# Four-layer graph network: inverse deviations as a power on GpSimd instead of a root on ScalarE and a reciprocal on VectorE

**Profiler page.** The page is one execution under the profiler, slowest core; times in us unless marked ns, Lnnn a source line. Parts: engine busy times, 40 slices in busy tenths (PEclk is TensorE's granted clock), DMA queues, the critical chain, the costliest instruction groups (busy, mean ns, idle before and its releaser), DMA issues. The chain is left out here.

```text
span 2455.8 us, 51163 instructions
## 1 busy us (share of the span) xinstructions
PE 2066.8 (84%) x12429; PEld 1602.7 (65%) x12429; DVE 1930.8 (79%) x6246; ACT 1531.7 (62%) x4995; POOL 1477.2 (60%) x1755
## 2 busy tenths in 40 slices
PE   2998899888778749998777997567769999899995
PEld 2887777777656639996665996456646666555553
DVE  3656999999769977886775876587768888698885
ACT  0677667666669966775665886477734444355553
POOL 1777888888444545554785773222245666478886
PEclk9999999999889979998999998898879999899998
DMA  5666766666555544655786554344343333212221
GB/s 87 216 224 221 225 225 232 228 223 226 163 164 180 166 151 142 195 177 154 236 255 175 182 194 138 113 133 151 120 129 84 88 87 87 71 51 65 65 65 37
DMA packets 291547, 376.19 MB, mean 153 GB/s; under 512 B 59003, under 2 KB 142897, under 8 KB 291259
## 3 DMA queue, kind: packets, MB, share of 16 engines
q1 hardware_dynamic: 265658, 321.84, 41.5%
q0 software_dynamic: 25600, 51.09, 7.9%
HBM read 167.38 MB, written 206.80 MB: 152 GB/s over the span
## 5 line engine op out<-in xcount | busy, mean ns | idle before, releaser
L1956 DVE SCALAR_TENSOR_TENSOR phase_added<-phase_p_w,relation,phase_added 128x128 f32<-128x128 f32 x1200 | 344.6, 343 | 11.9 <-PE phase_p_w L1870 8.9
L1870 PE MATMUL phase_p_w<-w_rel,phase_rowsT 128*128 128x512 f32 (+1 forms) x600 | 260.3, 527 | 0.4 <-ACT phase_rowsT L1922 0.4
L382 PE MATMUL phase_p_h<-W2c,phase_g 128*128 128x128 f32 x1568 | 207.8, 289 | 59.0 <-ACT phase_g L335 45.0
L540 POOL TENSOR_TENSOR phase_o<-phase_y,phase_r 128x512 f32<-128x512 f32 x98 | 106.6, 1088 | 247.1 <-DVE phase_r L346 246.2
L382 PEld LDWEIGHTS phase_p_h<-W2c,phase_g 128*128 128x128 f32 x1568 | 197.0, 203 | 83.7 <-issue 81.3
L1870 PE MATMUL phase_p_w<-w_rel2c,phase_rowsT 128*128 128x512 f32 (+1 forms) x600 | 245.2, 527 | 0.4 <-ACT phase_rowsT L1922 0.4
L774 POOL DMA_INDIRECT phase_rows<-H,src_row x200 | 196.1, 980 | 57.8 <-issue 39.4
L774 POOL DMA_INDIRECT phase_rows<-X,src_row x200 | 191.0, 955 | 61.9 <-PE phase_p_T L1555 37.1
L320 ACT ACTIVATE phase_sq<-phase_y 128x512 f32<-128x512 f32 x294 | 181.6, 632 | 63.7 <-DVE phase_y L449 60.0
L389 PE MATMUL phase_p_g<-phase_x1T,W 128*128 128x512 f32 x392 | 203.0, 600 | 1.6 <-PEq L665 1.3
L341 DVE TENSOR_REDUCE phase_ss<-phase_sq 128x4 f32<-128x512 f32 x294 | 198.1, 674 | 1.9 <-PEq L909 0.7
(11 more groups left out here) (268 smaller groups left out, 6616.0 us busy)
## 6 DMA issues: line engine op xcount, KB each, us to landing
H<-phase_h SPq DMA_DIRECT2D x196, 256.0 KB, 4.3
X<-phase_x SPq DMA_DIRECT2D x196, 256.0 KB, 3.6
phase_same<-same_keys SPq DMA_DIRECT2D x175, 256.0 KB
phase_xT<-in_x_columns SPq DMA_DIRECT2D x98, 256.0 KB, 3.8
Z<-phase_x SPq DMA_DIRECT2D x98, 256.0 KB, 2.3
phase_x<-X SPq DMA_DIRECT2D x98, 256.0 KB, 3.6
out<-phase_o SPq DMA_DIRECT2D x98, 256.0 KB
H<-R SPq DMA_DIRECT2D x50, 256.0 KB, 2.5
```

Source lines behind the costliest of these rows:

```text
L382: last = self.nc.tensor.matmul(self.P["p_h2"][:, t, :], self.buf(f"g{k}", g)[:, t, :], self.W["W2c"][:, k, :], start=(k == 0), stop=(k == 1))
L1870: nc.tensor.matmul(p_w[(PARTS * (t % UNROLL) + n) % BANKS][:, 0:b - a, :], rowsT[v][:, :], w[:, a:b, :], start=True, stop=True).then_inc(s ...
L1956: nc.vector.scalar_tensor_tensor(out=added[v][r % 2][:, :], in0=p_w[(PARTS * (t % UNROLL) + n) % BANKS][:, r % RG, :], scalar=plane(D["rel ...
```

**Starting point.**

- median of 3 runs: 2455.85 us (2450.74 to 2456.22)
- span of the profiled execution: 2455.8 us
- mean granted TensorE clock of that execution, share of full speed: 0.949
- TensorE (PE) busy: 2066.8 us, 84%
- VectorE (DVE) busy: 1930.8 us, 79%
- ScalarE (ACT) busy: 1531.7 us, 62%
- GpSimd (POOL) busy: 1477.2 us, 60%

**Reference program.**

```python
def _layernorm(x, axis=-1, eps=1e-05):
    m = jnp.mean(x, axis=axis, keepdims=True)
    v = jnp.var(x, axis=axis, keepdims=True)
    return (x - m) / jnp.sqrt(v + eps)
...
    x = _layernorm(x + _L0_gnn_ref(x, src, dst, ...), axis=-1)
    x = _layernorm(x + _L1_gnn_ref(x, edge_index, ...), axis=-1)
    x = _layernorm(x + _L2_gnn_ref(x, edge_index, L2_gnn_W, L2_gnn_a_src, L2_gnn_a_dst), axis=-1)
    x = _layernorm(x + _L3_gnn_ref(x, node_vec, edge_weight, edge_attr_42, ...), axis=-1)
```

**Patch.** In `gat_rows` and in `LastLayers`, the inverse deviation is computed on GpSimd by raising to the power -0.5. In `gat_rows` VectorE adds the small constant to the variances (beside its copy of the moments), GpSimd raises them, and both results have two buffers that take turns. In `LastLayers` GpSimd scales the total and adds the constant, and then raises it. A constant tile `minus_half` [128 x 4] is set once. The first two layers and the fourth layer's rows keep the root and the reciprocal.

```diff
--- before.py
+++ after.py
@@ -167,7 +167,7 @@
     sb = mem.sb
     for name, shape in (("ident", [F, F]), ("eps", [F, 1]), ("eps_squared", [F, 1]), ("Wsc", [F, F]), ("W1", [F, 2 * F]), ("W2c", [F, 2, F]),
                         ("root1", [F, F]), ("root2c", [F, F]), ("b_W1", [F, 2]), ("b_root1", [F, 1]),
-                        ("bsc", [F, F]), ("b2c", [F, F]), ("b4c", [F, F]), ("one", [F, 1]), ("b_root1_rows", [F, F]),
+                        ("bsc", [F, F]), ("b2c", [F, F]), ("b4c", [F, F]), ("one", [F, 1]), ("minus_half", [F, UNROLL]), ("b_root1_rows", [F, F]),
                         ("Wq", [F, F]), ("Wkv", [F, 2, F]), ("bqk", [F, 2, F]), ("bv", [F, F]), ("Wgat_src", [F, F + GAT_HEADS]), ("w_dst", [F, GAT_HEADS])):
         W[name] = sb(name, shape)
 
@@ -206,6 +206,7 @@
             pool.memset(W["ident"][:, :], 0.0).then_inc(ident_done, 1)
             pool.memset(W["eps"][:, :], EPS)
             pool.memset(W["eps_squared"][:, :], EPS * EPS)
+            pool.memset(W["minus_half"][:, :], -0.5)
             pool.memset(W["one"][:, :], 1.0).then_inc(ident_done, 1)
             pool.wait_ge(ident_done, 2)
             pool.affine_select(out=W["ident"][:, :], in_=W["ident"][:, :], compare_op=ALU.not_equal, fill=1.0,
@@ -323,6 +324,16 @@
         self.made(act, src, g)
         self.left(act, dst, inverse, g)
         act.activation(self.buf(dst, g)[:, :], self.buf(src, g)[:, :], ACT.Sqrt, bias=self.W[bias][:, :], scale=scale).then_inc(self.S[dst], 1)
+
+    def spread(self, pool, dst, src, inverse, g):
+        self.made(pool, src, g)
+        self.left(pool, dst, inverse, g)
+        pool.tensor_scalar(self.buf(dst, g)[:, :], self.buf(src, g)[:, :], 1.0 / F, EPS, ALU.mult, ALU.add).then_inc(self.S[dst], 1)
+
+    def power(self, pool, dst, src, user, g):
+        self.made(pool, src, g)
+        self.left(pool, dst, user, g)
+        pool.tensor_tensor(self.buf(dst, g)[:, :], self.buf(src, g)[:, :], self.W["minus_half"][:, :], ALU.pow).then_inc(self.S[dst], 1)
 
     def read_out(self, act, dst, bank, user, g):
         self.made(act, bank, g)
@@ -474,7 +485,7 @@
     def __init__(self, nc, mem, io, W):
         super().__init__(nc, mem, io, W,
                          {"x3": 6, "x3T": 2, "hT": 2, "h": 3, "y4": 3, "sq4": 1, "o": 3},
-                         {"ss4": 2, "sd4": 2, "r4": 2}, ("p_x3T p_h", "p_hT p_y4"), {"h": "H", "o": "out"})
+                         {"ss4": 2, "v4": 2, "r4": 2}, ("p_x3T p_h", "p_hT p_y4"), {"h": "H", "o": "out"})
         self.biased = mem.sem("d_y4_biased")
 
     def sp(self, sp, s):
@@ -505,8 +516,6 @@
             self.transposes("p_x3T", "x3", g)
 
     def act(self, act, s):
-        if (g := self.group(s, 20)) is not None:
-            self.root(act, "sd4", "ss4", "r4", g, "eps", 1.0 / F)
         if (g := self.group(s, 18)) is not None:
             self.square(act, "sq4", "y4", "ss4", g)
         if (g := self.group(s, 15)) is not None:
@@ -519,10 +528,8 @@
             self.read_out(act, "x3T", "p_x3T", "p_hT", g)
 
     def dve(self, dve, s):
-        if (g := self.group(s, 21)) is not None:
-            self.inverse(dve, "r4", "sd4", "o", g)
         if (g := self.group(s, 19)) is not None:
-            self.total(dve, "ss4", "sq4", ("sd4",), g)
+            self.total(dve, "ss4", "sq4", ("v4",), g)
         if (g := self.group(s, 14)) is not None:
             self.made(dve, "p_y4", g)
             p = self.P["p_y4"]
@@ -538,6 +545,9 @@
             self.made(pool, "r4", g)
             self.left_by_store(pool, "o", g)
             pool.tensor_tensor(self.buf("o", g)[:, :, :], self.buf("y4", g)[:, :, :], over_rows(self.buf("r4", g)), ALU.mult).then_inc(self.S["o"], 1)
+        if (g := self.group(s, 20)) is not None:
+            self.spread(pool, "v4", "ss4", "r4", g)
+            self.power(pool, "r4", "v4", "o", g)
 
 
 def prepare_edges(nc, io, W, D):
@@ -1150,6 +1160,36 @@
             self.nc.vector.reciprocal(self.inverse[:, :], self.dev[:, :]).then_inc(s["inverse_dev_full"], 1)
 
 
+class PowerNorm(Norm):
+
+
+    def __init__(self, nc, m, W, s):
+        super().__init__(nc, m, W, s)
+        self.variance = [m.sb(f"norm_variance{u}", [F, UNROLL]) for u in range(2)]
+        self.powers = [m.sb(f"norm_powers{u}", [F, UNROLL]) for u in range(2)]
+
+    def keep(self, dve, t):
+        s, j = self.s, t // UNROLL
+        if t % UNROLL == UNROLL - 1:
+            dve.wait_ge(s["moments_full"], t + 1)
+            wait(dve, s["normal_full"], t - 2 * UNROLL + 1)
+            wait(dve, s["inverse_dev_full"], j - 1)
+            self.nc.vector.tensor_scalar(self.variance[j % 2][:, :], self.moments[:, :, 1:2].rearrange("p t a -> p (t a)"), EPS, None, ALU.add).then_inc(s["dev_full"], 1)
+            self.nc.vector.tensor_copy(self.kept[j % 2][:, :, :], self.moments[:, :, :]).then_inc(s["moments_kept"], 1)
+
+    def power(self, pool, j):
+        s = self.s
+        pool.wait_ge(s["dev_full"], j + 1)
+        wait(pool, s["normal_full"], UNROLL * (j - 1))
+        pool.tensor_tensor(self.powers[j % 2][:, :], self.variance[j % 2][:, :], self.W["minus_half"][:, :], ALU.pow).then_inc(s["inverse_dev_full"], 1)
+
+    def rows_of(self, dve, out, y, t):
+        s, u, j = self.s, t % UNROLL, t // UNROLL
+        dve.wait_ge(s["inverse_dev_full"], j + 1)
+        dve.wait_ge(s["moments_kept"], j + 1)
+        self.nc.vector.tensor_scalar(out, y, self.kept[j % 2][:, u, 0:1], self.powers[j % 2][:, u:u + 1], ALU.subtract, ALU.mult).then_inc(s["normal_full"], 1)
+
+
 CENTRED = "squares_full squares_added dev_full inverse_dev_full normal_full "
 
 
@@ -1644,7 +1684,7 @@
         p_sum, p_T, p_root = ([m.pb(f"{n}{u}", [F, 512]) for u in range(2)] for n in ("p_sum", "p_T", "p_root"))
         s = m.named(SUMS + NORM + "weighted joined inverse_full mean_full low_full grown_full high_full y_full stored x3_transposed x3T_full "
                     "root_multiplied root_full root_stored")
-        norm = Norm(nc, m, W, s)
+        norm = PowerNorm(nc, m, W, s)
         loads = TileLoads(nc, m, io, s, "summed")
         by_head = lambda a: a.rearrange("p t (h d) -> p t h d", h=H4)
         pass_of = lambda t: (t // UNROLL, t - UNROLL + 1, t + 1)
@@ -1662,6 +1702,8 @@
                                            plane(D["R"], t, 0, F).rearrange("p (h d) -> p h d", h=H4),
                                            plane(D["scores"], t, 0, H4).unsqueeze(2).to_broadcast([F, H4, F // H4]),
                                            ALU.mult).then_inc(s["weighted"], 1)
+                    if (j := last_of(k, 14)) is not None:
+                        norm.power(pool, j)
                 over_all_tiles(step, places, lambda i: beside.dense.pool(pool, i))
 
             @block.tensor
@@ -1712,8 +1754,6 @@
                         act.wait_ge(s["x3_transposed"], t + 1)
                         wait(act, s["root_multiplied"], t - 1)
                         act.copy(x3T[v][:, :], p_T[v][:, 0:F]).then_inc(s["x3T_full"], 1)
-                    if (t := at(k, 13)) is not None:
-                        norm.deviation(act, t)
                 over_all_tiles(step, places, lambda i: beside.dense.act(act, i))
 
             @block.vector
@@ -1723,7 +1763,6 @@
                         norm.keep(dve, t)
                     if (t := at(k, 17)) is not None:
                         y = plane(D["Y"], t, 0, F)
-                        norm.invert(dve, t)
                         norm.rows_of(dve, y, y, t)
                     if (t := at(k, 6)) is not None and t % UNROLL == UNROLL - 1:
                         j, a, b = pass_of(t)
```

**Forecast.** No engine was taken as full: in the third layer's rows ScalarE's table loads hold up engines running in lockstep. Some 40 us of VectorE's waits go, the earlier dense groups sum to about nothing, giving 2414 us, range 2394 to 2438.

**After the run.** Change in run time: +0.72%.

The changed kernel takes 2473.93 us (median of 4 runs, 2470.59 to 2474.45) against 2456.03 us before: a ratio of 1.0072, with a 95% interval of 1.0054 to 1.0090. It is slower by 0.7%, 18 us, where 42 us less were forecast.

A forecast was written before the change was run, and what follows sets the result against it.

The forecast's parts named there:

- the 47 table loads: Third layer's rows: ScalarE's 24 and 23 loads of 1283 ns, 60.3 us in all, should vanish with the roots gone.
- 43 us of VectorE's waits: Third layer's rows: VectorE stands 35.0 us before that layer's reciprocal and 8.0 before the dense one; gain taken as 40 us.
- bounded by VectorE: Third layer's rows: VectorE's 179 us stay but for small operations, so the stage can't lose much more than 50 us.
- the sum for the dense groups ahead of the third layer's rows: Earlier dense groups: small gain from shorter waits on ScalarE, small loss from later gathers, in sum about nothing.
- the price of the power: GpSimd's power over four elements: estimated at most half a microsecond, from 437 ns for 128 elements and 1088 for 512.
- GpSimd's share: GpSimd beside the gathers, 1200 to 1300 us: busy for 79.94 of 100 us; in the third layer's rows 60.19 of 230.
- The way to the other side: Dense groups: power takes GpSimd about 3 us, 98 of them hold up gathers, ending near 2480 us; chance of slower 0.05.

**Why the prediction was wrong.**

**The third layer's rows.** Forecast was that the 47 table loads vanish there, and with them 43 us of VectorE's waits, worth 40 us. That came: the changed kernel has no load in the stage (before there were 49, with two of the dense groups' roots), VectorE waits 4.2 us for the new powers, and the stage went from 242.2 to 205.7 us, 36.5 us less. It was also rightly bounded by VectorE, which at 180 us of the stage's 205.7 is now the busiest engine there. But the forecast priced the gain by VectorE's waits for the root, and most of it does not hang on them. With the loads put back by an unused root on ScalarE, for which nobody waits, TensorE stood for ScalarE's copies again, 54.9 us against 46.3 before, and 22.7 of the 36.5 us were gone. That VectorE's waits come from the same loads of 1283 ns each is argued; the other 13.8 us were not taken apart (TensorE's granted clock, 0.87 in this stage before, 0.92 after and 0.89 with the unused root, may have a share in them), so that the gain came near 40 us is in part luck.

The Trainium skill, ScalarE: Activation LUTs, section What ACT_TABLE_LOAD costs, gives about 1283 ns for a load of any table set. The traces agree, with 1283 ns for each.

**The earlier stages.** The step that failed is the sum for the dense groups ahead of the third layer's rows, which was put at about nothing. They cost 53.6 us, and with that the forecast of 42 us less turned into 18 us more. With the root and the reciprocal kept for these 80 groups, and the rest of the change left in, the kernel took 2421.26 us, 34 us less than before (ratio 0.9869, 0.9853 to 0.9886), and the earlier stages took 662.2 us in place of 713.5. This is the main cause of the outcome: the addition and the power added on GpSimd for each of these groups. 32.0 of the 53.6 us were lost in the second layer's output rows, where GpSimd issues one gather after the other and has no time to give, 9.4 in the third layer's messages and 12.2 in the second layer's hidden rows.

Two misreadings led there: with a multiplication in place of the power 32.1 of the 53.6 us go, and 21.5 stay.

The first was the price of the power: at most half a microsecond was estimated from products over 128 and 512 elements. It takes 1111 ns over 4 elements, in the third layer's rows 1336; a multiplication in its place takes 284 ns. With that multiplication the kernel took 2434.03 us and the earlier stages 681.4 us in place of 713.5. An operation that no row shows was priced by another operation's rows.

The second was GpSimd's share. It was busy for 80 of 100 us from 1200 to 1300 us, and the sum of about nothing takes the rest for room. In that stage, the second layer's output rows, GpSimd's timeline has no room: a gather is busy for 0.95 us and the next one starts 1.25 us after it, as the time between them is the issue, which isn't counted as busy. What was added among the gathers lengthened them one to one: 22 groups times 1.25 us is 27.5 us, and the 100 gathers took 178.9 us in place of 151.3. The stage went from 178.7 to 210.7 us, with 4.3 of the 32.0 us behind the last gather, where 4 more groups stand. An unused addition and power, added to the kernel before and waiting for nothing, cost the stage 29.3 us. TensorE's granted clock, which fell in this stage from 0.96 to 0.89, is not the cause: at 0.92 the stage took 208.0 us with the unused operations and 193.5 with a multiplication in place of the power. So even at half a microsecond per group the sum would not have been nothing: the multiplication, with the addition some 0.55 us, still cost this stage 14.8 us.

In the third layer's messages it came by a shift of the limit: before, TensorE was busy there for 100.00 of the 100 us from 1370 to 1470, and GpSimd's 70 us were room indeed. After, a stretch in the same stage, 1420 to 1520 us, has TensorE at 94.50 and GpSimd at 84.55 with 95 operations, which with the issue of the gathers is nearly full. The waits of TensorE's weight loads (PEld) for gathered rows in this stage show it, before and after (us in total, times, longest):

```profile
PEld phase_p_T L1554 <- DMA phase_rows<-X,src_row: 5.3, 3, 3.8
```

```profile
PEld phase_p_T L1594 <- DMA phase_rows<-X,src_row: 15.3, 19, 3.5
```

The stage lost 9.4 us. With the multiplication it lost 0.8, and this wait was 4.5 us.

**The hidden rows stay partly open.** They lost 12.2 us in the change and 5.9 with the multiplication, but only 1.3 where the same operations were added with no wait and the root was kept. So it isn't GpSimd's time alone. What the trace shows is a collision: the dense product on GpSimd no longer waits for a reciprocal of VectorE, starts at another moment, and runs beside VectorE's product `inner`, before and after:

```profile
L1405 DVE TENSOR_SCALAR phase_inner<-phase_mid,dinv 128x128 f32<-128x128 f32 x100 | 42.4, 424 | 4.4 <-PE phase_p_T L1352 4.2
```

```profile
L1445 DVE TENSOR_SCALAR phase_inner<-phase_mid,dinv 128x128 f32<-128x128 f32 x100 | 47.0, 470 | 4.5 <-PE phase_p_T L1392 4.2
```

The mean hides what happens: the median falls from 405 to 279 ns, but 15 of the 100 take over 0.6 us (20.4 us together), each ending 0.08 to 0.10 us after a dense product. Before there were 5 (6.6 us), and 5 again in the two runs in which this stage took within 1.3 us of its time before, with the root kept and with the unused power. One such case, of the changed kernel's timeline:

```profile
1045.69 1.42 DVE L1445 TENSOR_SCALAR phase_inner<-phase_mid,dinv 128x128 f32<-128x128 f32 x1
1045.97 1.05 POOL L547 TENSOR_TENSOR phase_o<-phase_y,phase_r 128x512 f32<-128x512 f32 x1
...
1047.03 0.28 DVE L1447 TENSOR_TENSOR Y<-Y,b2c 128x128 f32<-128x128 f32 x1
...
1047.66 0.27 ACT L1419 COPY phase_whole<-phase_p_sum 128x128 f32<-128x128 f32 x1 [0.86 <-DVE phase_mid L1452]
```

`inner`, 0.28 us when nothing holds it up, ends at 1047.11, just after GpSimd's product at 1047.02, and the copy `whole` then waits 0.86 us. ScalarE's waits for `mid` grew from 12.1 to 31.5 us in this stage. That this makes the 12.2 us is argued, and was not tried by itself. The count of such cases does not give the loss either: with the multiplication 8 of `inner` and 11 of the VectorE operations around it were held up like this, and the stage lost 5.9 us.

The Trainium skill, SBUF — State Buffer, section SBUF: two separate sides, has VectorE and GpSimd share a port pair as an exclusive lock: of a GpSimd operation and a VectorE operation in a two-port mode or with two inputs in SBUF, the one that starts first holds it for the whole instruction, and the other is blocked. The timeline above, where `inner` takes 1.42 us and ends 0.09 us after GpSimd's product, agrees with the blocking; but by the starts shown `inner` came first, by 0.28 us, and was yet the one held up. Whether `inner` runs in such a mode no run here shows.

**The way to the other side** was named as a power of about 3 us that holds up the gathers, ending near 2480 us. The mechanism was that one in the output rows and the messages. That the kernel ended within 6 us of it, at 2473.93 us, is luck: the price was nearly three times the 1.1 us measured, and 1.1 us was enough because GpSimd had next to no slack among the gathers of the output rows: two gaps, 2.7 us together, in 151.3.

**What to carry to other kernels.**

An engine that issues indirect transfers can be full at a busy share of 72 to 80%, as GpSimd was here (128.37 of a stage's 178.70 us, 79.94 of 100 us inside it): look at its timeline, and if one operation follows the other with only issue in between, what is added there costs its whole length. A change that takes two functions of different tables apart on ScalarE pays in the stage where they alternate, here the third layer's rows with 49 loads. In the three earlier stages, which had one load in all, the same move bought nothing and should be left out, as the run with the root kept for their groups showed (2421.26 us in place of 2473.93). Before an operation is moved to another engine, its own price there has to be known; a row of another operation with more elements is no bound on it.

**What the runs showed of the hardware.**

A power over 128 x 4 elements takes GpSimd 1.0 us at least (1.04 us median, 1.11 us mean in the dense groups), nearly four times a multiplication of the same shape (284 ns on average). One indirect gather of 128 rows takes GpSimd some 0.95 us busy and 1.25 us of its time. The granted clock of TensorE differed between executions of one kernel: 0.952 to 0.935 on average with an unused power per group. In one of these, a 50 us stretch was granted 0.59, between the two levels of 1.2 and 2.4 GHz and near the lower, after 50 us with TensorE busy for 48.40 us at 1.00. What made it fall no run shows: in the kernel before, TensorE was busy for 100.00 of 100 us at 1.00, and the 50 us behind them had 0.95.
